# Attention's closing work and the first expert units reordered in an eight-core token model kernel

**Profiler page.** The page is one execution under the profiler, slowest core; times in us unless marked ns, Lnnn a source line. Parts: engine busy times, 40 slices in busy tenths (PEclk is TensorE's granted clock), DMA queues, the critical chain, the costliest instruction groups (busy, mean ns, idle before and its releaser), DMA issues. The chain is left out here.

```text
span 193.3 us, 4432 instructions; the slowest of 8 cores (191.0 to 193.3 us)
## 1 busy us (share of the span) xinstructions
PE 166.2 (86%) x1503; PEld 148.8 (77%) x1503; DVE 123.8 (64%) x443; ACT 115.4 (60%) x314; POOL 76.4 (40%) x164
## 2 busy tenths in 40 slices
PE   0993988677799899999895999779799999999993
PEld 0993976565777788978774899669598888999991
DVE  4006775294674778796666823786979799955343
ACT  0200318786685587659840699837488778756561
POOL 0022866762501084124132242673736355334231
PEclk9997599999999999999999559999999999999999
DMA  6999993477630369940000000000000000000000
GB/s 173 249 303 285 224 302 117 123 177 157 155 112 3 81 175 280 288 203 3 0 3 0 0 5 0 2 0 3 0 0 0 5 13 0 3 0 10 3 0 21
DMA packets 7272, 16.81 MB, mean 87 GB/s; under 512 B 1746, under 2 KB 3426, under 8 KB 6994
## 3 DMA queue, kind: packets, MB, share of 16 engines
q1 hardware_dynamic: 6290, 14.11, 26.1%
q10 hardware_dynamic: 960, 2.43, 4.3%
HBM read 13.44 MB, written 0.18 MB: 70 GB/s over the span
## 5 line engine op out<-in xcount | busy, mean ns | idle before, releaser
L1207 ACT ACTIVATE e_gate<-ps,k_b 128x181 f32<-128x181 f32 (+3 forms) x120 | 39.1, 379 | 15.9 <-PE ps L1406 14.4
L1406 PE MATMUL ps<-k_n2T,k_Wi 128*128 128x90 f32 (+1 forms) x240 | 43.9, 281 | 0.0
L1406 PEld LDWEIGHTS ps<-k_n2T,k_Wi 128*128 128x128 f32 x240 | 40.2, 205 | 0.2
L1405 PE MATMUL ps<-e_start,k_Wh 128*128 128x181 f32 (+1 forms) x128 | 33.1, 341 | 2.6 <-DVE e_start L1311 2.6
L900 PE MATMUL ps<-f_w_tok,f_shared 128*128 128x128 f32 (+5 forms) x120 | 19.2, 339 | 8.3 <-DMA f_shared<-in_patches 5.3
L900 PEld LDWEIGHTS ps<-f_w_tok,f_shared 128*128 128x128 f32 (+5 forms) x120 | 18.8, 216 | 8.5 <-DMA f_w_tok<-in_tok_W 5.2
L1266 POOL TENSOR_TENSOR e_ig<-e_gate 128x181 f32<-128x181 f32 (+2 forms) x24 | 11.4, 476 | 32.4 <-ACT e_gate L1207 32.4
L1405 PEld LDWEIGHTS ps<-e_start,k_Wh 128*128 128x128 f32 x128 | 19.3, 191 | 5.1 <-DVE e_start L1311 3.4
L656 ACT ACTIVATE f_logits<-f_logits,f_top 120x709 f32<-120x709 f32 x18 | 16.0, 890 | 11.5 <-DVE f_top L834 11.4
L1005 PE MATMUL ps<-f_kS,f_q_hi 128*120 128x512 f32 (+1 forms) x48 | 17.5, 366 | 1.3 <-DVE f_top L834 0.9
L834 DVE CUSTOM_DVE_ANT_0 f_logits<-ps,f_bias 120x709 f32<-120x709 f32 x18 | 15.9, 893 | 3.6 <-issue 3.6
(11 more groups left out here) (155 smaller groups left out, 357.6 us busy)
## 6 DMA issues: line engine op xcount, KB each, us to landing
k_Wi<-in_Wi SPq DMA_DIRECT2D x1, 2048.0 KB, 10.0
k_Wh<-in_Wh SPq DMA_DIRECT2D x1, 2048.0 KB, 16.9
f_bias<-in_bias SPq DMA_DIRECT2D x6, 332.3 KB, 15.5
f_shared<-in_patches ACTq DMA_DIRECT2D x3, 574.0 KB, 10.0
k_Wh<-in_text SPq DMA_DIRECT2D x4, 384.0 KB, 14.2
f_kS<-f_k_hi SPq DMA_DIRECT2D x8, 177.5 KB, 2.8
f_kS<-f_k_lo SPq DMA_DIRECT2D x8, 177.5 KB, 3.0
k_w_mlp<-in_w_mlp SPq DMA_DIRECT2D x2, 256.0 KB, 4.2
```

Of the source, the lines that this page charges most:

```text
L1207: act.activation(gate(u, g), gate_psum(u, g), ACT.Tanh if g == GG else ACT.Sigmoid, bias=keep["b"][:, UNITS[u][1], g:g + 1]).then_inc(S["g ...
L1405: pe.matmul(out, keep["Wh"][:, e, cols], begin(u, H), start=True, stop=False)
L1406: ins = pe.matmul(out[:, 0:x.shape[1]], keep["Wi"][:, e, cols], x, start=st == 0, stop=True)
```

**Old kernel.**

| | before |
| --- | --- |
| median of 3 runs, us | 195.74 (195.38 to 197.8) |
| profiled execution's own time, us | 195.39 |
| span of its slowest core (core 1), us | 193.3 |
| spans of the 8 cores, us | 191.0 to 193.3 |
| PE busy | 166.2 us (86%) |
| DVE / ACT / POOL busy | 64% / 60% / 40% |
| mean granted TensorE clock, core 1 | 0.956 (0.956 to 0.982 over the cores) |

**Task.**

```python
h = concat([tokens(x), txt], axis=1)                  # (4, 709, 128)
# attention block
a = softmax(q @ k.T * scale + rel_bias) @ v           # 8 heads
x1 = layernorm(n + a @ w_out + b_out)
h = h + layernorm(x1 + gelu(x1 @ w_mlp1 + b1) @ w_mlp2 + b2)
# expert block on f = layernorm(h)
top_vals, top_idx = top_k(f @ router_w + router_b, 2)
rw = softmax(top_vals)
# each expert e, for each token: 4 LSTM steps over the batch axis,
# inputs masked by the choice of e for that step
gates = xt @ Wi + h @ Wh + b
c = sigmoid(f_) * c + sigmoid(i_) * tanh(g_);  hh = sigmoid(o_) * tanh(c)
y = sum over the two chosen experts of rw * (hh @ Wo + bo)
h = h + y
```

**Modification.** The copy of the last attention values, their head sums, the reciprocal and the normalisation leave the end of the front phase. They run in the expert phase: ACT's copy ahead of unit 0, PE's sums behind unit 0, DVE's part ahead of its first unit. For group 0 the product with the layer-norm gain is taken ahead of the wait for the reciprocal root, the third residual runs at tile 24 where it ran at 26, and the last normalisation, its transpose on PE and the copy on ACT run in the front phase. The expert phase begins with unit 0 where it began with the projection of group 1, the transpose of group 0 and its routing. The routing of group 0 follows unit 0, the projection of group 1 follows unit 1, and the rest of group 1's closing chain stands one to four units later than before; its MLP's gelu moves from unit 2 to unit 6, its last normalisation from 8 to 10, its choice of experts from 10 to 11, the layout of its routes from 11 to 12. The transpose of those routes stays behind unit 12. No arithmetic is added or left out.

```diff
--- before.py
+++ after.py
...
 def side_by_side(bank, n, rows=P):
     return bank[0:rows, 0:BG * n].rearrange("p (b c) -> p b c", b=BG)
+
+
+TURN, AV = 4 * BANK, 6 * BANK
+LAST = B * GROUPS - 1
+
+
+def copy_out(act, keep, C, ps, gi):
+    act.wait_ge(C["av_psum"], gi + 1)
+    if gi >= 2:
+        act.wait_ge(C["att_ready"], gi - 1)
+    act.activation(keep["oT"][:, gi % 2, :], ps[:, AV:AV + NQ], ACT.Copy).then_inc(C["oT_ready"], 1)
+
+
+def sums(pe, keep, C, ps, gi):
+
+    pe.wait_ge(C["oT_ready"], gi + 1)
+    pe.matmul(ps[:, AV + P:AV + P + NQ], keep["head_sum"][:], keep["oT"][:, gi % 2, :], start=True, stop=True).then_inc(C["sum_psum"], 1)
+
+
+def invert(dve, keep, C, ps, gi):
+    dve.wait_ge(C["sum_psum"], gi + 1)
+    if gi >= 1:
+        dve.wait_ge(C["o_scaled"], gi)
+    dve.reciprocal(keep["inv"][:], ps[:, AV + P:AV + P + NQ]).then_inc(C["inv_ready"], 1)
+
+
+def normalise(engine, keep, C, gi):
+
+    b, g = divmod(gi, GROUPS)
+    o = keep["oT"][:, gi % 2, :]
+    engine.wait_ge(C["inv_ready"], gi + 1)
+    engine.tensor_tensor(o, o, keep["inv"][:], ALU.mult).then_inc(C["o_scaled"], 1)
+    engine.wait_ge(C["o_scaled"], gi + 1)
+    engine.tensor_scalar(keep["att"][:, g, b, :], o, keep["b_v"][:, g:g + 1], None, ALU.add).then_inc(C["att_ready"], 1)
 
...
@@ -289,14 +323,19 @@
     norm_stats(dve, c, S, 3 * gr + 1, lambda t: c["r2"][:, t, :], NQ, BG)
 
 
-def third_residual(dve, keep, c, S, gr):
+def scale_residual(dve, keep, c, S, gr):
 
     n = 3 * gr + 1
-    dve.wait_ge(S["rstd_ready"], n + 1)
+    dve.wait_ge(S["moments_ready"], n + 1)
     for i in range(BG):
         ins = dve.scalar_tensor_tensor(c["yn"][:, i, :], c["r2"][:, i, :], c["mom"][0:NQ, n % 2, i, 0:1], keep["rows"][0:NQ, R_LN2G],
                                        ALU.subtract, ALU.mult)
     ins.then_inc(S["y_scaled"], 1)
+
+
+def third_residual(dve, keep, c, S, gr):
+    n = 3 * gr + 1
+    dve.wait_ge(S["rstd_ready"], n + 1)
     dve.wait_ge(S["y_scaled"], gr + 1)
     for i in range(BG):
         ins = dve.scalar_tensor_tensor(keep["h1"][:, gr * BG + i, :], c["yn"][:, i, :], c["rstd"][0:NQ, n % 2, i:i + 1],
...
-            for n in range(N + TURN_LAG + 2):
-                if TURN_LAG + 1 <= n <= N + TURN_LAG:
+            for n in range(N + TURN_LAG + 1):
+                if n >= TURN_LAG + 1:
                     copy_turned(n - TURN_LAG - 1)
                 if n == 22:
                     gelu(act, keep, c, C, closing_bank, 0, 1)
@@ -657,12 +680,13 @@
                                    ).then_inc(S["exp_done"], 1)
                 if n < PIECES_N:
                     read_piece(n)
-                if n >= G_TILES + TURN_LAG + 1 and (n - TURN_LAG - 1) % G_TILES == 0:
-                    copy_out((n - TURN_LAG - 1) // G_TILES - 1)
+                if G_TILES + TURN_LAG + 1 <= n <= N + TURN_LAG and (n - TURN_LAG - 1) % G_TILES == 0:
+                    copy_out(act, keep, C, ps, (n - TURN_LAG - 1) // G_TILES - 1)
                 if n == 19:
                     scale_tokens(act, keep, c, C, closing_bank, 0)
                 if n == 21:
                     gelu(act, keep, c, C, closing_bank, 0, 0)
+            keep_turned(act, keep, C, closing_bank, 0)
 
...
@@ pool, front @@
             norm_rstd(pool, c, C, 0, NQ)
-            normalise(pool, 4)
+            normalise(pool, keep, C, 4)
             mlp_residual(pool, keep, c, C, 0)
-            normalise(pool, 5)
+            normalise(pool, keep, C, 5)
             norm_rstd(pool, c, C, 1, NQ)
-            normalise(pool, 6)
             norm_rstd(pool, c, C, 2, NQ)
+            normalise(pool, keep, C, 6)
 
...
@@ -878,17 +896,17 @@
                 if n < PIECES_N:
                     low_piece(n)
                 if n >= G_TILES + TURN_LAG + 2 and (n - TURN_LAG - 2) % G_TILES == 0:
-                    invert((n - TURN_LAG - 2) // G_TILES - 1)
+                    invert(dve, keep, C, ps, (n - TURN_LAG - 2) // G_TILES - 1)
                 if n == 17:
                     first_residual(dve, keep, c, C, closing_bank, 0)
                 if n == 18:
                     first_norm(dve, c, C, 0)
                 if n == 23:
                     second_residual(dve, c, C, closing_bank, 0)
-                if n == 26:
+                    scale_residual(dve, keep, c, C, 0)
+                if n == 24:
                     third_residual(dve, keep, c, C, 0)
-            dve.wait_ge(loads["closing"], 16 * 8)
-            normalise(dve, B * GROUPS - 1)
+            third_norm(dve, keep, c, C, 0)
 
         @block.tensor
         def _(pe):
...
@@ tensor, front @@
+                        pe.wait_ge(loads["closing"], 16 * 8)
+                    sums(pe, keep, C, ps, (n - TURN_LAG - 1) // G_TILES - 1)
                 if n == 19:
                     turn_tokens(pe, keep, C, closing_bank, 0, c["x1n"], 1, C["x_turned"])
                 if n == 20:
                     mlp_inner(pe, keep, c, C, closing_bank, 0, 0)
                 if n == 22:
                     mlp_outer(pe, keep, c, C, closing_bank, 0)
+            turn_tokens(pe, keep, C, closing_bank, 0, c["n2"], 2, C["n2_turned"])
 
 
...
@@ -1228,22 +1242,24 @@
                 act.activation(s["mask"][:, e, M_A1:M_A2 + 1, :], bank7[:, 0:3 * NQ].rearrange("p (m q) -> p m q", m=3), ACT.Copy
                                ).then_inc(S["spread1_read"], 1)
 
-            keep_turned(act, keep, C, bank5, 0)
-            choice_weights(act, c, C, 0)
+            copy_out(act, keep, C, ps, LAST)
             for u in range(U):
-                if u == 1:
+                if u == 2:
+                    choice_weights(act, c, C, 0)
+                if u == 5:
                     scale_tokens(act, keep, c, C, bank7, 1)
                 gate_values(u, 0)
                 if u >= 1:
                     tanh_c(u - 1)
-                if u == 10:
+                if u == 11:
                     keep_turned(act, keep, C, bank7, 1)
                 gate_values(u, 1)
-                if u == 2:
-                    keep_routes(act, keep, C, bank6, 0)
+                if u == 4:
+                    keep_routes(act, keep, C, bank5, 0)
+                if u == 6:
                     gelu(act, keep, c, C, bank7, 1, 0)
                     gelu(act, keep, c, C, bank4, 1, 1)
-                if u == 10:
+                if u == 11:
                     choice_weights(act, c, C, 1)
                 if u == 12:
                     keep_routes(act, keep, C, bank7, 1)
...
@@ -1286,15 +1302,15 @@
                 pool.tensor_copy(s["start2"][:, e], s["state1"][:, e, :, AB:AB + 1].broadcast_to([P, 2, AB])).then_inc(S["filled2"], 1)
 
             for u in range(U + 1):
-                if u == 0:
-                    norm_rstd(pool, c, C, 3, NQ)
                 if u < U:
                     inputs(u)
-                if u == 1:
+                if u == 3:
+                    norm_rstd(pool, c, C, 3, NQ)
+                if u == 5:
                     mlp_residual(pool, keep, c, C, 1)
-                if u == 6:
+                if u == 8:
                     norm_rstd(pool, c, C, 4, NQ)
-                if u == 7:
+                if u == 9:
                     norm_rstd(pool, c, C, 5, NQ)
                 for e in due(u, 1, 3):
                     fill1(e)
...
@@ -1356,23 +1372,29 @@
                 dve.wait_ge(S["y_psum"], st + 1)
                 dve.tensor_tensor(s["out"][:, st, :], output_psum(st), keep["h1"][:, st, :], ALU.add).then_inc(S["out_ready"], 1)
 
-            third_norm(dve, keep, c, C, 0)
-            first_residual(dve, keep, c, C, bank7, 1)
-            choose_experts(dve, keep, c, C, bank6, 0)
-            first_norm(dve, c, C, 1)
-            lay_out_routes(dve, keep, c, C, 0)
+            invert(dve, keep, C, ps, LAST)
+            normalise(dve, keep, C, LAST)
             for u in range(U + 1):
                 if u >= 1:
                     hidden(u - 1)
-                if u == 5:
+                if u == 1:
+                    choose_experts(dve, keep, c, C, bank5, 0)
+                if u == 2:
+                    first_residual(dve, keep, c, C, bank7, 1)
+                if u == 3:
+                    lay_out_routes(dve, keep, c, C, 0)
+                if u == 4:
+                    first_norm(dve, c, C, 1)
+                if u == 8:
                     second_residual(dve, c, C, bank7, 1)
-                if u == 7:
+                    scale_residual(dve, keep, c, C, 1)
+                if u == 9:
                     third_residual(dve, keep, c, C, 1)
-                if u == 8:
+                if u == 10:
                     third_norm(dve, keep, c, C, 1)
-                if u == 10:
+                if u == 11:
                     choose_experts(dve, keep, c, C, bank7, 1)
-                if u == 11:
+                if u == 12:
                     lay_out_routes(dve, keep, c, C, 1)
                 if u in LATER:
                     forget(u)
...
@@ -1450,9 +1472,7 @@
```

(65 more changed lines are left out.)

**Effect.** Slower: a run takes 7.7% more time than it did.

| | before | after |
| --- | --- | --- |
| median, us | 195.65 | 212.45 |
| ratio after / before, 95% interval | | 1.0768 (1.0704 to 1.0833) |
| profiled execution's own time, us | 195.39 | 212.4 |
| spans of the 8 cores, us | 191.0 to 193.3 | 202.2 to 210.3 |
| mean granted clock of the cores | 0.956 to 0.982 | 0.910 to 0.958 |

A forecast was written before the change was run, and what follows sets the result against it. The prediction took the handover to be bound by a chain of closing work ahead of unit 0, not by an engine. Its terms summed as 195.7 - 2.8 + 1.4 = 194.3 us, range 191.4 to 197.2.

The forecast's parts named there:

- Unit 0 starts 3.7 us earlier: At the handover: work taken out of unit 0's way lets it start near 104.0 us instead of 107.70, 3.7 us earlier.
- Step 0 (the first eight units) ends 1.7 to 3 us earlier, taken as 2.8 us: Expert phase: PE idle time and ACT's earlier start gain 1.7 us, or 3 or more if ACT limits; 2.8 taken.
- Waits at units 10 to 12 cost a net 1.4 us: Units 8 to 13: PE waits some 1.5 us longer for group 1's route layout; net cost 1.4 us.
- The clock was counted once, as a possible gain: Step 0: a shorter handover gap may keep the clock up, ending it 3 us or more earlier, otherwise about 1.7.
- The strongest way to a slower kernel, 199.0 us: Units 10 to 12: exposed layout and normalisation add 2.5 us each against 1.7 gained; slower by over 2%: chance 0.06.

**Why the prediction was wrong.**

The main cause of the measured outcome is where the closing chain stands in the expert loop. PE executes its matmuls in the order of its list. The change puts closing pieces on PE so close behind the DVE or ACT work that feeds them that PE stands still at five of them, for 1.3 to 3.7 us each, 12.0 us in all on core 0. With only these late places put into the kernel before, and its handover untouched, the time went from 197.0 to 216.9 us (ratio 1.100). That is more than the whole change lost (195.65 to 212.45 us, 1.077). About half of the loss, at the least, is the half clock that the new pauses brought: with PE kept busy in the waits the ratio was 1.0377. The Trainium skill, in "PSUM — Partial Sum Buffer", section "Engine vs sequencer instructions", says that the queues of ScalarE, VectorE and GpSimdE are strictly first in, first out and that matmuls start in program order. By that rule a piece that waits delays everything behind it, and the trace agrees: PE stood still for 3.7 us ahead of a transpose of 0.26 us, with unit 4 ready.

Point by point:

- **Unit 0 starts 3.7 us earlier: right.** On core 0 it started 4.4 us earlier; the medians of the eight cores are 3.9 us apart (106.5 and 102.6 us).
- **Step 0 (the first eight units) ends 1.7 to 3 us earlier, taken as 2.8 us: wrong, and the largest error.** On core 0 it ended 6.2 us later (126.7 against 120.5 us) and lasted 24.4 us instead of 13.8. The step took PE and ACT to be nearly full there and took what was gained from their idle time. For ACT that was half true, as it had been busy for only 3.50 of the first 5 us. And it did not ask in which order the three queues meet. Before, DVE did the choice and layout of routes and the first norm ahead of its first hidden state, while PE and ACT were in units 0 to 2. In the loop the same DVE work stands behind hidden states, which wait for ACT and for the gates from PE, and PE holds back the next unit's gates until that DVE work is done. PE's idle time in step 0 rose from 0.5 to 7.9 us. With all pieces of the loop put back near their places of before, but these still behind the first hidden states, the ratio to before was 1.0345 and step 0 took 24.0 us on core 0, as with the change. With these pieces ahead of the loop, PE's pieces of step 0 a unit earlier and the early unit 0 kept, the ratio was 1.0146 (199.5 us against 196.5) and step 0 ended 3.4 us late instead of 6.2. So these places explain about half of the delay of step 0; the other half is told below, as far as it is known.
- **Waits at units 10 to 12 cost a net 1.4 us: right kind, wrong size.** Units 8 to 12 took 7.5 us more on core 0. PE waited 2.6 us for the layout of routes, near the 2.3 us that the forecast comes to, and 1.9 us for the last normalisation; the matmuls of these units took 5.4 us longer, at a clock of 0.76 against 1.00. With this half alone moved in the kernel before, the median rose by 9.2 us, from 196.5 to 205.65.
- **The clock was counted once, as a possible gain. It was a loss.** The prediction hoped that a shorter gap at the handover would keep the clock up. The new pauses brought it down again instead. On core 0, PE was busy all of the 9.5 us behind a pause of 1.9 us and all of the 10 us behind one of 2.6 us, at a granted clock of 0.50, that is 1.2 GHz. With 38 matmuls of no use put in front of the waits the kernel took 204.5 us where it had taken 212.45, although it did more. So about 8 of the 16.8 us are clock, and that is the least of it: the slower cores set the time, and on three cores the clock was down in step 0 all the same (0.73, 25.4 to 25.6 us, against 20.4 us on the four cores at 1.00). On core 0 of that run the clock stayed at 1.00, and the 19 units behind the closing work took 53.1 us, the time of before, against 57.7. The Trainium skill, in "TensorE: Matmul & The Clock Gate", section "HAM oscillation — how this bites in real kernels", describes a kernel in which the work behind each of its repeated waits for data started at the half rate. By that each wait costs more than its length. The traces agree for the waits of 2.5 to 3.7 us ahead of the two transposes of routes, on all 8 cores, and only in part for the wait of 1.9 us: behind it the clock fell on three cores and stayed at 1.00 on the other five.
- **The strongest way to a slower kernel, 199.0 us**, named the exposed layout and normalisation, which is the right mechanism for the later half. It left out step 0 and the clock behind each pause, and so ended 13 us short.

That the early start of unit 0 brings nothing was not foreseen either. The projection of group 1 was not idle overhead ahead of unit 0: it begins the chain that step 0 waits for. With the head sums behind the change of phase and unit 0 it started 0.8 us later even with the closing pieces back ahead of the loop, and units 0 and 1, done early, only gave PE a wait of 2.5 us. In the kernel with the closing pieces ahead of the loop, on core 0, unit 8 came at 123.9 us against 120.5 before. About 1 us of this is the later MLP. Ahead of the MLP's first product the mean clock was 0.95 while PE was busy for 4.35 of 9.5 us, and from there to unit 8 it was 0.75, against 0.90 before: the half clock fell on work that mattered. How the remaining 2.3 us divide between this and the wait for the masks of the chosen experts ahead of unit 8 was not tried. Nor is the moved handover without worth everywhere: with all late places in, the kernel with it took 1.077 times the kernel before, and the one without it 1.100 times.

**What to carry to other kernels.**

Engines that run fixed lists are coupled by order, so a piece on the matmul engine needs a lead over its producer that is counted in time, not in loop steps: one unit of 0.9 us did not cover a layout of 2.1 us, and the wait there only went from 3.7 to 3.1 us. Before work is moved to let something start earlier, follow which chain sets the end of the stage; here it was the chain that had been moved back. And price a new pause on TensorE with the half clock behind it: here the clock was about half of the loss at the least, though not every pause brought it down.

**What the runs showed of the hardware.**

A pause of 1.9 us near the end of a stretch with PE busy for 6.32 of 9 us was followed by the half clock, and the half clock stayed for about 9.5 us of unbroken matmuls. On five other cores of the same execution the same pause, in the same program, was followed by 1.00 (core 3: PE busy for 2.58 of the 5 us ahead of its end). Pauses of 2.5 to 3.7 us were followed by 0.50 on all 8 cores, where PE waited for the two layouts of routes. On cores 6 and 7 a pause of 2.5 us ahead of the outer MLP product was followed by 1.00.

Matmuls on an identity matrix, with results that nobody reads, kept the granted clock at 1.00 throughout the expert phase on core 0 alone (101.75 to 196 us). In step 0 it was at 1.00 on four cores, at 0.92 on one and at 0.73 on three, and step 0 took 20.4, 21.8 and 25.4 to 25.6 us. On cores 3, 4 and 7 it fell for a while behind the pause of 1.6 us that was left ahead of the second transpose of routes (0.63 to 0.66 in the 3 us behind it). So the filling does not hold the clock on every core.
